# A vision tower on one core: rank search over three tiles at a time, weights loaded in pieces and earlier, new orders in three stages

**Trace summary.** How to read it: one execution, slowest core, us unless ns; L and a number is a source line. 1 busy time by engine, 2 the same in 40 slices (tenths; PEclk the granted TensorE clock), 3 DMA queues, 4 the chain that set the end, 5 groups by cost and what they waited for, 6 DMA issues and landing times. The chain is left out here.

```text
span 3203.8 us, 54120 instructions
## 1 busy us (share of the span) xinstructions
PE 2750.4 (86%) x15668; PEld 2338.3 (73%) x15668; DVE 2234.1 (70%) x7895; ACT 1856.5 (58%) x3970; POOL 700.4 (22%) x936
## 2 busy tenths in 40 slices
PE   8799999999999997999999999868766766767666
PEld 6488888888888886999999999646544554545455
DVE  4366766766667663666666666573649999999996
ACT  1255555555565553444444444455558888888885
POOL 0034434434434342000000000005002222222221
PEclk9899999999999998999999999999977878888876
DMA  8323223232232231000000000000000000000000
GB/s 320 125 70 77 61 73 74 60 77 70 64 76 66 69 77 43 1 1 0 0 0 0 0 0 0 6 0 0 0 16 1 6 6 8 6 8 5 8 6 13
DMA packets 99367, 119.60 MB, mean 37 GB/s; under 512 B 18409, under 2 KB 93425, under 8 KB 98866
## 3 DMA queue, kind: packets, MB, share of 16 engines
q1 hardware_dynamic: 98818, 117.36, 13.3%
q10 hardware_dynamic: 432, 0.99, 0.1%
HBM read 38.06 MB, written 4.72 MB: 13 GB/s over the span
## 5 line engine op out<-in xcount | busy, mean ns | idle before, releaser
L1013 ACT ACTIVATE moe_gel<-banks,moe_up_b 128x384 f32<-128x384 f32 x384 | 220.8, 581 | 365.6 <-PE banks L932 365.3
L1069 DVE SCALAR_TENSOR_TENSOR moe_hid<-banks,moe_up_b,moe_gel 128x384 f32<-128x384 f32 x384 | 235.0, 617 | 211.2 <-ACT moe_gel L1013 211.2
L550 PE MATMUL banks<-att_u_hi,att_m_lo 128*128 128x288 f32 x1024 | 327.7, 320 | 2.0 <-DVE att_z L815 2.0
L551 PE MATMUL banks<-att_u_hi,att_m_hi 128*128 128x288 f32 x1024 | 301.8, 295 | 0.0
L552 PE MATMUL banks<-att_u_lo,att_m_hi 128*128 128x288 f32 x1024 | 301.4, 294 | 0.0
L940 PE MATMUL banks<-moe_w_down,moe_hid 128*128 128x128 f32 x2304 | 290.2, 276 | 1.2
L940 PEld LDWEIGHTS banks<-moe_w_down,moe_hid 128*128 128x128 f32 x2304 | 282.4, 191 | 5.7 <-issue 5.0
L930 PE MATMUL banks<-moe_x_hi,moe_w_lo 128*128 128x384 f32 x768 | 281.2, 366 | 4.0 <-POOL moe_x_lo L913 2.8
L932 PE MATMUL banks<-moe_x_hi,moe_w_hi 128*128 128x384 f32 x768 | 258.6, 337 | 0.0
L931 PE MATMUL banks<-moe_x_lo,moe_w_hi 128*128 128x384 f32 x768 | 258.3, 336 | 0.0
L499 POOL TENSOR_TENSOR att_zs<-att_z 128x576 f32<-128x576 f32 x128 | 201.4, 1595 | 184.8 <-ACT att_z L713 127.7
(11 more groups left out here) (347 smaller groups left out, 7542.4 us busy)
## 6 DMA issues: line engine op xcount, KB each, us to landing
x<-in_x SPq DMA_DIRECT2D x32, 858.0 KB, 4.6
att_kk<-att_k_hi SPq DMA_DIRECT2D x256, 72.0 KB, 2.1
att_kk<-att_k_lo SPq DMA_DIRECT2D x256, 72.0 KB, 2.1
att_qq<-att_q_hi SPq DMA_DIRECT2D x256, 72.0 KB, 2.1
att_qq<-att_q_lo SPq DMA_DIRECT2D x256, 72.0 KB, 2.1
out_tokens<-pat_final SPq DMA_DIRECT2D x24, 192.0 KB, 2.1
fold_w<-in_att_w SPq DMA_DIRECT2D x1, 2048.0 KB, 17.8
moe_w_up<-in_moe_up SPq DMA_DIRECT2D x1, 2048.0 KB
```

Of the source, the lines that this page charges most:

```text
L550: mm(out, w["m_lo"][:, m], u_hi[:, of_head(h)], start=h == 0, stop=False)
L551: mm(out, w["m_hi"][:, m], u_hi[:, of_head(h)], start=False, stop=False)
L1013: f(gel[c][:, :], bank[2 * c][:, 0:CHUNK], ACT.Gelu_apprx_sigmoid, bias=up_b[:, 4 * e + c:4 * e + c + 1]).then_inc(s["gelu"], 1)
L1069: v.scalar_tensor_tensor(out=hid[e % 2][:, c * CHUNK:(c + 1) * CHUNK], in0=bank[2 * c + 1][:, 0:CHUNK], scalar=up_b1[:, m:m + 1], in1=gel[ ...
```

**Starting point.**

| stretch, us from the start | stage | PE busy | DVE busy | ACT busy | granted clock of TensorE |
|---|---|---|---|---|---|
| 60 to 1250 | attention | 1126.5 | 758.0 | 634.6 | 0.99 |
| 1250 to 1300 | start of the experts | 32.8 | 22.3 | 21.2 | 0.73 |
| 1340 to 1900 | experts | 559.0 | 359.5 | 244.5 | 1.00 |
| 2030 to 2120 | convolution | 64.6 | 58.6 | 51.2 | 0.94 |
| 2280 to 2360 | recall | 62.3 | 46.1 | 50.7 | 0.94 |
| 2600 to 3000 | patterns, 13 windows | 278.6 | 398.0 | 352.2 | 0.83 |

**Reference program.**

```python
h = tok(x)                                       # patches @ W + b, class token, positions
h = h + attn(layernorm(h))                       # linear attention, 8 heads:
    q, k = exp(clip(_x @ qw + qb, -10, 10)), exp(clip(_x @ kw + kb, -10, 10))
    qkv = q . cumsum(k v);  den = q . cumsum(k)
    y = x + _ln(qkv / den);  relu(relu(y @ w1 + b1) @ w2 + b2) + x
h = h + ffn(layernorm(h))                        # 8 experts, top 2, all experts computed:
    acc += ((up + 1.0) * quick_gelu(gate)) @ Wd + bd, weighted by tok_w[:, e]
h = h + memory(layernorm(h))                     # causal convolution of 4 taps, then
    q = l2norm(xc @ q_w.T);  out_t = q_t + gelu(q_t @ w1_t) @ w2_t   # w1_t, w2_t from gates of xc
h = h + patterns(layernorm(h)):
    input_acts = gelu(x @ input_patterns.T);     keep the top 64 of 512, zero the others
    process_acts = gelu(kept @ proc_w.T);        top 128 of 256, softmax over them
    agg = softmax weights @ process_values
    output_acts = gelu(agg @ out_w.T);           keep the top 64 of 512
    out = kept_out @ output_patterns
```

**Change tried.**

1. Patterns: the picking of the star moves from two operations per tile (compare with the rank, multiply, accumulate) and one check per tile into the class `Pick`, which does each step for all three tiles in one instruction. `climb` and `keep` of the next search issue these steps between their own, and the memset that releases the flags' matmul (`far`) comes after `keep` of the input tiles. The flags are nine times as wide and are reduced on VectorE; three reciprocals become one.
2. Weights: the experts load the small tensors first, then the up weights in eight pieces with a semaphore each; each piece is split when it lands. Weights of convolution, gates, recall and patterns are fetched during the experts.
3. Attention: on VectorE the clip of q and the product with the summed keys go ahead of the centring of z. On TensorE the denominators' matmuls go ahead of `mlp1(2)`, and the scores of the second image come behind the first half of `mlp1(3, 0:4)`.
4. Convolution and recall: ScalarE does its two roots in the other order in the convolution. In recall TensorE's and ScalarE's work for the variance of one quad goes ahead of the next quad's centring.

```diff
# patterns, VectorE
+                class Pick:
+                    def equal(self):
+                        chain.after(self.ranked)
+                        self.equalled = chain.mark(tt(self.here, over(core.iota48[:, 0:self.steps], NT),
+                                                      self.togo[:, :].unsqueeze(2).to_broadcast([P, NT, self.steps]),
+                                                      ALU.is_equal))
+                    def products(self):
+                        chain.after(max(self.found[-1], self.equalled))
+                        tt(self.both[:, :, 0], self.here, self.rungs[:, :, 0:self.steps], ALU.mult)
+                        self.multiplied = chain.mark(tt(self.both[:, :, 1], self.here, self.rungs[:, :, 1:self.steps + 1],
+                                                        ALU.mult))
+                    def star(self):
+                        chain.after(self.multiplied)
+                        self.starred = chain.mark(v.tensor_reduce(self.cand[:, :, 8 * self.parts + 6:8 * self.parts + 8],
+                                                                  self.both, AX.X, ALU.add))
+                    def check(self):
+                        chain.after(self.starred)
...
+                        return chain.mark(tt(checks[:, self.base:self.base + NT, 0:self.parts + 1], eighths, star, ALU.is_ge))
...
# climb
+                    if other:
+                        other.equal()
                     for t in range(NT):
                         chain.after(masked_[t])
                         for q in range(QUARTERS):
-                            last = v.max(cand[t][:, 8 * q:8 * q + 8], below[t][:, q * P:(q + 1) * P])
+                            last = v.max(seen(t, 8 * q, 8 * q + 8), below[t][:, q * P:(q + 1) * P])
                         quartered.append(chain.mark(last))
+                        if other and t == 0:
+                            other.products()
+                        if other and t == 1:
+                            other.star()
+                    if other:
+                        settled.append(other.check())
...
                     for t in range(NT):
-                        chain.after(next8[t])
-                        v.scalar_tensor_tensor(out=stage[t][:, 0:STEPS], in0=core.iota48[:, 0:STEPS],
-                                               scalar=togo_[:, t:t + 1], in1=rung(t, 0, STEPS),
-                                               op0=ALU.is_equal, op1=ALU.mult, accum_out=star[:, t:t + 1])
-                        starred.append(chain.mark(v.scalar_tensor_tensor(
-                            out=stage[t][:, STEPS:], in0=core.iota48[:, 0:STEPS], scalar=togo_[:, t:t + 1],
-                            in1=rung(t, 1, LADDER), op0=ALU.is_equal, op1=ALU.mult,
-                            accum_out=cand[t][:, 8 * QUARTERS + 7:8 * QUARTERS + 8])))
...
-                        checked = chain.mark(v.tensor_scalar(checks[t][:, :], eighths, star[:, t:t + 1], None,
-                                                             ALU.is_ge, ALU.add, accum_out=far[:, base + t:base + t + 1]))
...
# window
+                    if b:
+                        at_least(dve, s["tr_in"], NT * (j + 2))
+                        if c:
+                            held = keep(act_in[par], kept_in, cand_in, waiting)
+                            settled.append(waiting.check())
...
                     chain.after(max(settled))
                     v.memset(carrier[:, 1:2], 0.0).then_inc(s["far"], 1)
...
-                    v.tensor_copy(redo[:, 0:3 * NT], FLAGS_AT)
+                    v.tensor_reduce(redo[:, 0:3 * NT], heads(FLAGS_AT, 3 * NT), AX.X, ALU.add)
...
# experts, SyncE
-                for dst, src in ((w_up, dram["moe_up"]), (w_down, dram["moe_down"]), (router, dram["moe_router"]),
-                                 (router_b, dram["moe_router_b"].to_broadcast([P, E])),
+                for dst, src in ((router, dram["moe_router"]), (router_b, dram["moe_router_b"].to_broadcast([P, E])),
                                  (down_b, dram["moe_down_b"]), (up_b, dram["moe_up_b"])):
-                    sp.dma_start(dst[:, :], src).then_inc(s_w, 16)
+                    sp.dma_start(dst[:, :], src).then_inc(s_small, 16)
+                for e in range(E):
+                    piece = slice(e * PIECE, (e + 1) * PIECE)
+                    sp.dma_start(w_up[:, piece], dram["moe_up"][:, piece]).then_inc(s_up[e], 16)
+                    if e == 0:
+                        sp.dma_start(w_down[:, :], dram["moe_down"]).then_inc(s_down, 16)
+                sp.dma_start(core.taps[:, :], dram["mem_conv"]).then_inc(core.mem_in, 16)
+                sp.dma_start(core.mem_w[:, :], dram["mem_w"]).then_inc(core.mem_in, 16)
+                for name, tile in core.pat_w.items():
+                    sp.dma_start(tile[:, :], dram[f"pat_{name}"]).then_inc(core.pat_in, 16)
...
# attention, TensorE
-                    if e:
-                        pe.wait_ge(s["zc"], 2 * c + 2)
-                        mlp1(2)
                     if a:
                         for half in range(2):
                             pe.wait_ge(s["qc"], 2 * n + half + 1)
                             mm(bank[half][:, 0:PAIR], core.blk, ksum[:, half * PAIR:(half + 1) * PAIR],
                                start=True, stop=True).then_inc(s["den"], 1)
-                    if b:
-                        pe.wait_ge(s["mask"], 6 * m + 3)
-                        scores(1)
+                    if e:
+                        pe.wait_ge(s["zc"], 2 * c + 2)
+                        mlp1(2)
...
-                        mlp1(3, range(0, 4))
+                        mlp1(3, range(0, 2))
+                    if b:
+                        pe.wait_ge(s["mask"], 6 * m + 3)
+                        scores(1)
+                    if e:
+                        mlp1(3, range(2, 4))
...
# recall, ScalarE (TensorE alike)
-                    if there(c):
-                        act.wait_ge(s["ch"], c + 1)
-                        at_least(act, s["ssq"], c - 1)
-                        f(heads(square[par][:, :], 2), halves(CH[par]), ACT.Square).then_inc(s["sq"], 1)
                     if there(d):
                         nc.scalar.preload_act_table_set("natural_log_exp_and_others")
                         act.wait_ge(s["ssq"], d + 1)
...
                         f(rstd[:, :], lnv[:, :], ACT.Exp, scale=-0.5).then_inc(s["rstd"], 1)
+                    if there(c):
+                        act.wait_ge(s["ch"], c + 1)
...
```

More of the change, by code:

```diff
@@ L166, in sb, with claim @@
         return (ctx or self.ctx).enter_context(self.nc.sbuf_tensor(name, shape, dt))
+    def claim(self, mem):
+        self.x, self.decay, self.shift = self.sb("x", [P, TOK]), self.sb("decay", [P, L]), self.sb("shift", [P, L])
+        shapes = {"in": (P, NIN), "proc": (P, NIN // P * NPROC), "val": (P, NPROC // P * DPV), "ow": (DPV, NOUT),
+                  "out": (P, NOUT // P * D)}
+        self.pat_w = {n: self.sb(f"pat_w_{n}", list(shape)) for n, shape in shapes.items()}
+        self.taps, self.mem_w = self.sb("conv_taps", [P, TAPS + 1], mem), self.sb("mem_w", [P, 7 * P], mem)
+        self.mem_in, self.pat_in = self.sem("mem_weights_in"), self.sem("pat_weights_in")
     def tiles(self, phase, mem):
@@ L808, in cycle @@
                                                  0.0, ALU.mult, ALU.add).then_inc(s["scan"], 1)
+                    if a:
+                        dve.wait_ge(s["exp"], 4 * n + 4)
+                        v.tensor_scalar(q, q, CLIP_HI, CLIP_LO, ALU.min, ALU.max).then_inc(s["qclip"], 1)
+                        dve.wait_ge(s["qclip"], n + 1)
+                        dve.wait_ge(s["scan"], 4 * n + 4)
+                        for half in range(2):
+                            nx = slice(half * PAIR, (half + 1) * PAIR)
+                            tt(ksum[:, nx], q[:, nx], ksum[:, nx], ALU.mult).then_inc(s["qc"], 1)
                     if e:
@@ L894, in experts @@
         acc = sb("acc", P, CHUNK)
-        s_w = core.sem("moe_weights_in")
+        s_small, s_down = core.sem("moe_small_in"), core.sem("moe_down_in")
+        s_up = [core.sem(f"moe_up_in{e}") for e in range(E)]
         names = ("w_hi w_lo x_hi x_lo lnv b1 ch sq ssq rstd xn router gap e2 tokw tokwT_ps tokwT up gelu hid down acc fin out chain_a chain_b")
@@ L1046, in step @@
                         nc.scalar.copy(x_hi[par][:, :], xn[par][:, :]).then_inc(s["x_hi"], 1)
+                        if not b:
+                            act.wait_ge(s_small, 16 * 4)
+                            for e in range(E):
+                                piece = slice(e * PIECE, (e + 1) * PIECE)
+                                act.wait_ge(s_up[e], 16)
+                                nc.scalar.copy(w_hi[:, piece], w_up[:, piece]).then_inc(s["w_hi"], 1)
                     if b:
@@ L1642, in patterns @@
         three_ = lambda name, *shape: [sb(f"{name}{t}", *shape) for t in range(NT)]
```

(46 more changed lines are left out.)

133 lines of the change are left out of this document (61 added, 72 removed).

**After the run.**

| | median us | lowest to highest | runs |
|---|---|---|---|
| before | 3201.9 | 3199.1 to 3208.8 | 4 |
| after | 3116.0 | 3114.5 to 3118.6 | 4 |

A forecast was written before the change was run, and what follows sets the result against it. VectorE was taken to bound the patterns and TensorE attention, with stage gains adding: 36 (search) + 19 (weights) + 6 (attention) + 6 (orders) = 67 us, so 3136 us, 8 times in 10 between 3100 and 3176.

The forecast's parts named there:

- new orders shorten waits, an estimate of 6 us: Convolution and recall: reordered work was claimed to shorten waits, an estimated saving of 6 us.
- VectorE is the limit, so 1.5 us in 24 windows, 36 us: Patterns: with VectorE busy 398.0 of 400 us, cheaper star picking was to save 1.5 us in 24 windows, 36 us.
- 1.9 less had been said: Patterns' searches: 15 wider instructions replacing 27 small ones were to save about 1.9 of about 4.3 us a window.
- the masks' 19.8 us go, 6 us net: Attention: TensorE's 19.8 us of mask waits go, but `mlp1(2)` needs z, now centred later; 6 us net saved.
- 11, 4.5 and 4 us: Weights, first matmuls of experts, convolution and patterns: TensorE's DMA waits of 13.8, 6.3, 8.1 us shrink, saving about 19 us.
- The way to a slower kernel: Attention: `mlp1(2)` waits 1.6 us in 30 cycles, 48 us; ScalarE holds patterns' windows at 30.8 us; near 3232 us.

**Why the prediction was right in its total and wrong in its terms.**

The forecast was 3136 us (3100 to 3176), faster; 3116.0 us came, faster by 86 us instead of 67. The direction and the range hold, but the terms do not, and that the total came out near is luck: some 36 us that were missing in the patterns were made up by some 47 in recall and convolution and 12 in attention. The main cause of the measured outcome is the new order of the work in recall and convolution: putting it back cost 33 and 15 us, 48 of the 86. Attention, with new orders too, gave 17.9 us, the weights 19 to 23. The search in the patterns, for which more than half of the total was forecast, gave nearly nothing.

**Recall and convolution: "new orders shorten waits, an estimate of 6 us". Mis-sized; 57 us came, 9 of them not from the order (4.9 at the wait for weights).** With recall's old order put back alone the kernel took 3149.0 us, 33 more, and with the convolution's old order put back alone 3130.6, 15 more (one of its four runs took 3099.6; the stage itself went from 104.6 to 119.9 us). The trace before had the price: in recall, ScalarE waited in each of 16 steps for TensorE ahead of a square, 38.1 us in all, and TensorE for ScalarE's logarithm, 22.9 us; in the convolution ScalarE waited 22.1 us for sums while the other root, ready to be taken, kept VectorE waiting 25.2 us. None of these engines was near its limit there (in recall TensorE was busy 106.6 of 140.7 us), so the waits set the length of a step; which of them is worth how much only the put-backs show. The 6 us were set down without reading those waits.

**Patterns: "VectorE is the limit, so 1.5 us in 24 windows, 36 us". This step failed.** The picks themselves were sized well: those of the three searches fell from 4.3 to 2.1 us a window by the trace, and 1.9 less had been said. VectorE's busy time in the stage fell by only 21 us (0.9 a window), since the weighing of the probabilities, beside a GpSimd instruction, took 29 us more. And a VectorE busy 398.0 of 400 us did not mean that the other engines' loops had room below it. (Those 400 us held 12.6 windows of 31.7 us, too, not 13 of 30.8.) ScalarE's window is a loop of its own: 3.50 us, a chain of TensorE's matmuls that ScalarE waits for, and 12.24 us. With a chain of 15.3 us it was 31.1 us before, against a mean window of 31.7: so by these two numbers a faster VectorE could bring some 0.6 us a window until this loop took over, not 1.5. The prediction had counted ScalarE's 27.1 us of work and named its waits for TensorE, but did not add up the loop.

With the faster VectorE the other loop also became longer. TensorE finished its share earlier and sat idle 4.4 to 8.8 us in the steady windows, waiting for the probabilities; the chain behind this pause ran at a granted clock of 0.84 to 0.90 instead of 0.99, so partly at the lower of the two levels, 1.2 instead of 2.4 GHz, and took 16.1 to 17.2 us. The mean distance of two windows rose from 30.7 to 31.2 us, 9.7 us over the stage. That this lengthening is due to the pause was shown by filling it: with 16 spare matmuls a window, whose results nobody reads, the clock in the chain was 1.00, the chain took 15.1 us, the patterns 801.1 instead of 817.9, and the kernel 3100.7 us, 15 less than the change. With 40, which outlast the pause, it took 3158.4 us. So the pause accounts for 16.8 us, about half of the 36 that were missing. What was left to win beyond that is seen in one execution of the kernel with recall's old order, whose windows came every 30.3 us, with pauses of at most 2.0 us and the clock at 1.00: its patterns took 784.0 us, 38.3 less than before, 34 of them beyond the weights, which is about the 36 that were forecast.

The Trainium skill, "TensorE: Matmul & The Clock Gate", section "HAM oscillation — how this bites in real kernels", describes matmuls that run at half the clock after each pause, there a wait for a DMA. This trace agrees for a wait for ScalarE: 2.82 us instead of 1.52 for the same twelve matmuls. The Trainium skill, "Perfetto Trace Analysis", section "Identifying the Most-Contended Engine", says that the engine with the highest occupancy is the one to optimize first. Here that brought little: VectorE had the highest, its busy time in the patterns fell by 21 us (765.1 to 744.1), and the stage by 4.4.

**Attention: "the masks' 19.8 us go, 6 us net". Mis-sized; 17.9 us came.** Centring z later was expected to cost most of the gain, 13.8 of the 19.8 us, but TensorE waited for it only 7.6 us in all, ahead of a part of the first feed-forward product: 12.2 net. What brought the other 5.7 us is open. Moving VectorE's product with the summed keys ahead of the centring also took it out of GpSimd's way, from 1582 to 456 ns, which no row had been read for; whether that shortened the stage was not shown. How the 17.9 us are shared between the moves was not tried.

**Weights: "11, 4.5 and 4 us". Right for the experts and the patterns; in the convolution up to 9 came.** The experts gained 9.8 us: 14.7 at the first matmul with up weights, less 4.9 for ScalarE, which now waits for a piece and converts the remaining ones ahead of its first GELU. In the patterns the first window came 4.1 us earlier. In the convolution 9 us remain when the order is put back, 4.9 of them ahead of the first matmul.

**The way to a slower kernel**, 1.6 us of waiting for the late centring in each of 30 cycles, did not come about: the longest such wait was 0.6 us. Its second half, ScalarE's loop holding the patterns' windows, did, at 31.9 to 33.0 us.

**What to carry to other kernels.**

An engine that is busy 99% of a loop is not proved to be its only limit: add up the other engines' loops too, each with the chain that it waits for, and see whether one has the same length. In this case, work taken from one engine widened another's pause ahead of a chain of matmuls, so look at the granted clock of the chain itself, not of the stage; spare matmuls fitted to the pause gave 15 us back, and too many cost 42. Where no engine is near its limit, read the waits step by step: here 2.3 us in 16 steps was worth more than all the instructions saved in the busiest engine.

**What the runs showed of the hardware.**

- The same twelve matmuls took 1.52 us behind matmuls and 2.82 us behind a pause of 4.75 us; behind a pause of 1.53 us they took 1.52 us.
- The same code can run in two rhythms: with recall's old order four executions took 3148.5 to 3153.5 us and one 3117.0 us. In the quick one, the only one of the five that was traced, the pause ahead of the chain stayed between 0.5 and 2.0 us in the steady windows; in the trace of the change, with the same code in this stage, it was 4.4 to 8.8. What sets which rhythm a run takes is open.
- A VectorE instruction that ran beside GpSimd's spreading of the ranks was slowed. In the changed kernel this met the weighing of the probabilities, one of whose three instructions then took 2.03 us instead of 0.48 in most windows (rows below): 60.5 us over the stage instead of 31.3. With 16 spare matmuls the weighing took 32.5 us in all, but other VectorE instructions took longer, and VectorE's busy time stayed at 744.4 us.

```profile
2635.71 2.29 POOL L1804 TENSOR_TENSOR pat_spread<-pat_act_proc,const 128x768 f32<-128x768 f32 x1
...
2636.26 2.03 DVE L2201 SCALAR_TENSOR_TENSOR pat_prob<-pat_spread,pat_cand_proc,pat_expo 128x256 f32<-128x256 f32 x1
2638.22 0.48 DVE L2201 SCALAR_TENSOR_TENSOR pat_prob<-pat_spread,pat_cand_proc,pat_expo 128x256 f32<-128x256 f32 x1
```
